# Token blocks and latents' weights first, whole-row transfers, logits inside the first gate product

### What does this kernel compute?

```
b = _layernorm(x)                                   # 4 x 256 x 512
q = b @ Wq.T                                        # 32 heads of 128
lat = interleaved(b @ Wk_down.T, b @ Wv_down.T)     # 8 x 64: the latents
k, v = k_half(lat) @ Wk_up.T, v_half(lat) @ Wv_up.T # 8 heads of 128, each used by 4 of q's
o = softmax(causal(q k.T / sqrt(128))) v
x = x + _layernorm(o @ Wo.T)
f = _layernorm(x)
combine = top 2 of softmax(f @ gate_w.T), scaled to the sum 1
y = shared expert (512 wide) + sum over 16 experts (128 wide) of combine * down(silu(gate) * up)
x = x + _layernorm(y)
```

### Which lines change?

Both token blocks are loaded first, then the latents' weights and those of the first query group, each chunk in one transfer; the order of the chunks is changed. Both blocks' statistics are computed before either is normed, and both are transposed before the first product. Latents are computed before the first query product, and the small steps behind are put in another order on each engine. In the feed-forward part the logits are computed between the two halves of the first gate product, each half of the float32 transpose is copied right behind its high part, and the shift of x1 by the mean comes after the second expert is chosen. The cut pieces keep their sizes.

```diff
--- before.py
+++ after.py
@@ -48,7 +48,7 @@
 
 def weight_stream():
 
-    stream = [("q", 0), ("lat", 0), ("q", 1), ("k", 0), ("v", 0)]
+    stream = [("lat", 0), ("q", 0), ("k", 0), ("q", 1), ("v", 0)]
     for i in range(NG):
         stream += [("o", j) for j in PROJECTED[i][0] + PROJECTED[i][1]]
         if i + 2 < NG:
@@ -97,7 +97,7 @@
 
 TO_CUT = [("o", i) for i in range(NG - 3)] + [("o", NG - 2), ("gu", 0), ("gu", 2)]
 FFN_TO_CUT = [("gu", 3)] + [("dn", u) for u in range(1, PAIRS - 2)] + [("dn", PAIRS - 1)] * 2
-WARM_START, WARM_FIRST, WARM_MIDDLE = 9, 15, 11
+WARM_START, WARM_FIRST, WARM_MIDDLE = 9, 10, 11
 
 
 def build_program(nc, x, mask_in, w_q, w_lat, w_k, w_v, w_o, w_gate, w_gu, w_dn, out):
@@ -198,7 +198,6 @@
         x_landed = [sem(f"x_landed{i}") for i in range(2)]
         mask_landed = sem("mask_landed")
         gate_landed = sem("gate_landed")
-        first_landed = [[sem(f"first_landed{c}_{q}") for q in range(4)] for c in range(BY_QUARTERS)]
         raw_landed = [sem(f"raw_landed{i}") for i in range(RAW_SLOTS)]
         whole_landed = {what: sem(f"{what}_landed") for what in WHOLE}
         out_stored = sem("out_stored")
@@ -226,13 +225,10 @@
         y_centred, y_added = sem("y_centred"), sem("y_added")
 
 
-        def landed(c, q):
-
-            if c < len(first_landed):
-                return first_landed[c][q], 16
+        def landed(c):
+
             n = RING_AT[c]
-            slot = n % RAW_SLOTS
-            return raw_landed[slot], 16 * (n // RAW_SLOTS + (slot >= len(first_landed)))
+            return raw_landed[n % RAW_SLOTS], 16 * (n // RAW_SLOTS + 1)
 
         def used_up(c):
 
@@ -274,14 +270,9 @@
                 cols = quarters(c) * QUARTER
                 sp.dma_start(raw[slot][:, 0:cols], dram[what][i]).then_inc(raw_landed[slot], 16)
 
-            sp.dma_start(x_in[0][:], x[0:P]).then_inc(x_landed[0], 16)
-            for c in range(len(first_landed)):
-                for q in range(4):
-                    at = slice(q * QUARTER, (q + 1) * QUARTER)
-                    sp.dma_start(raw[c][:, at], dram[STREAM[c][0]][0][:, at]).then_inc(first_landed[c][q], 16)
-                    if c == 0 and q == 0:
-                        sp.dma_start(x_in[1][:], x[P:2 * P]).then_inc(x_landed[1], 16)
-            for c in range(len(first_landed), len(STREAM)):
+            for t in range(2):
+                sp.dma_start(x_in[t][:], x[t * P:(t + 1) * P]).then_inc(x_landed[t], 16)
+            for c in range(len(STREAM)):
                 chunk(c)
                 if c == AT["k", 0]:
                     sp.dma_start(mask[:], mask_in).then_inc(mask_landed, 16)
@@ -485,21 +476,18 @@
             pe.wait_ge(consts_ready, 1)
             keep_warm(WARM_START)
             turn_x(0)
+            turn_x(1)
             keep_warm(WARM_FIRST)
-            queries(0, (0, 1))
-            turn_x(1)
-            queries(0, (2, 3))
             latents()
+            queries(0)
+            early_keys(0)
             turn_queries(0)
-
+            early_keys(1)
+            scores(0)
+            early_keys(2)
+            early_keys(3)
             queries(1)
-            early_keys(0)
-            scores(0)
-
-            early_keys(1)
-            early_keys(2)
             values(0)
-            early_keys(3)
             values(1)
             turn_queries(1)
 
@@ -581,8 +569,8 @@
 
             turn_x1()
             gate_up(0, (0, 1))
+            logits()
             gate_up(0, (2, 3))
-            logits()
             for u in range(PAIRS):
                 if u + 1 < PAIRS:
                     gate_up(u + 1, range(CH))
@@ -678,30 +666,28 @@
 
             dve.wait_ge(x_landed[0], 16)
             stats(X0, x_in[0][:])
-            normalise(xn[0], x_in[0], X0, 2)
-            xT_low(0)
-            cut(1)
             dve.wait_ge(x_landed[1], 16)
             stats(X1, x_in[1][:])
-            cut(1)
+            normalise(xn[0], x_in[0], X0, 2)
             normalise(xn[1], x_in[1], X1, 1)
+            xT_low(0)
+            xT_low(1)
+            cut(6)
+            odd_latents(0)
+            odd_latents(1)
             cut(2)
-            xT_low(1)
+            odd_latents(2)
+            odd_latents(3)
             nc.vector.tensor_scalar(x_in[0][:], x_in[0][:], mean_var[:, X0, 0:1], None,
                                     ALU.subtract).then_inc(x_centred, 1)
-            cut(pieces_to(("lat", 0)) - n_cut[0])
-            odd_latents(0)
-            odd_latents(1)
-            cut(pieces_to(("q", 1)) - n_cut[0])
-            odd_latents(2)
-            odd_latents(3)
+            cut(2)
             dve.wait_ge(mask_landed, 16)
             row_max(0)
             normalise_probs(0)
+            cut(1)
             v_low(0)
             cut(1)
             v_low(1)
-            cut(1)
 
 
             for i in range(NG):
@@ -739,10 +725,11 @@
             stats(R, x1[:])
             for half in range(2):
                 cs = slice(2 * half, 2 * half + 2)
+                dve.wait_ge(x1T_done, half + 1)
                 low(xT_hi_done, 3 + half, xT_lo[:, cs, 0:OWN],
                     bank_x1[half].rearrange("p (c q) -> p c q", c=2), xT_hi[:, cs, 0:OWN], xT_lo_done)
 
-            cut(2)
+            cut(1)
 
             def route():
 
@@ -794,8 +781,6 @@
 
             dve.wait_ge(rstd_done, R + 1)
             route()
-
-            nc.vector.tensor_scalar(x1[:], x1[:], mean_var[:, X0, 0:1], None, ALU.add).then_inc(x1_shifted, 1)
             for u in range(PAIRS):
                 todo = pieces_to(FFN_TO_CUT[u]) - n_cut[0]
                 if u < PAIRS - 1:
@@ -813,6 +798,8 @@
                                                         op0=ALU.mult, op1=ALU.add))
                     choose(top2, second, left)
                     combine()
+
+                    nc.vector.tensor_scalar(x1[:], x1[:], mean_var[:, X0, 0:1], None, ALU.add).then_inc(x1_shifted, 1)
                     todo = ahead
                 cut(todo - ahead)
 
@@ -845,7 +832,7 @@
 
                 for c, q in PIECES[n_cut[0]:n_cut[0] + n]:
                     n_cut[0] += 1
-                    act.wait_ge(*landed(c, q))
+                    act.wait_ge(*landed(c))
                     if RING_AT[c] >= CUT_SLOTS:
                         act.wait_ge(*used_up(CUT[RING_AT[c] - CUT_SLOTS]))
                     copy(cut_piece(cut_hi, c, q), raw_piece(c, q)).then_inc(hi_done, 1)
@@ -908,27 +895,27 @@
 
 
             xT_high(0)
-            cut(4)
             xT_high(1)
-            cut(pieces_to(("lat", 0)) - n_cut[0])
-            q_out(0)
+            cut(6)
             even_latents(0)
             even_latents(1)
-            cut(pieces_to(("q", 1)) - n_cut[0])
+            cut(2)
             even_latents(2)
             even_latents(3)
+            q_out(0)
+            k_out(0)
             q_turn_out(0)
+            k_out(1)
+            cut(2)
+            k_out(2)
+            k_out(3)
+            exponentials(0)
             q_out(1)
-            k_out(0)
-            k_out(1)
-            exponentials(0)
-            k_out(2)
+            cut(1)
             v_high(0)
-            k_out(3)
             cut(1)
             v_high(1)
             q_turn_out(1)
-            cut(1)
 
 
             for i in range(NG):
@@ -962,12 +949,10 @@
 
             cut(2)
             for half in range(2):
-                high(turn_mm, 3 + half, xT_hi[:, 2 * half:2 * half + 2, 0:OWN],
-                     bank_x1[half].rearrange("p (c q) -> p c q", c=2), xT_hi_done)
-
-            for half in range(2):
-                high(xT_lo_done, 3 + half, x1T[:, 2 * half:2 * half + 2, :],
-                     bank_x1[half].rearrange("p (c q) -> p c q", c=2), x1T_done)
+                two = bank_x1[half].rearrange("p (c q) -> p c q", c=2)
+                high(turn_mm, 3 + half, xT_hi[:, 2 * half:2 * half + 2, 0:OWN], two, xT_hi_done)
+                copy(x1T[:, 2 * half:2 * half + 2, :], two).then_inc(x1T_done, 1)
+
             act.wait_ge(router_step, NE + 2)
 
             act.wait_ge(rstd_done, R + 1)
```

### What did one profiled run look like?

The page is one execution under the profiler, slowest core; times in us unless marked ns, Lnnn a source line. Parts: engine busy times, 40 slices in busy tenths (PEclk is TensorE's granted clock), DMA queues, the critical chain, the costliest instruction groups (busy, mean ns, idle before and its releaser), DMA issues.

```text
span 162.7 us, 2489 instructions; the slowest of 8 cores (162.0 to 163.0 us)
## 1 busy us (share of the span) xinstructions
PE 151.9 (93%) x830; PEld 126.4 (78%) x830; DVE 135.2 (83%) x319; ACT 114.8 (71%) x211; POOL 3.5 (2%) x12
## 2 busy tenths in 40 slices
PE   6977998999999999999999999999999999999980
PEld 6855986678677678878888888786868888888870
DVE  2568681469799799999989899999699999999944
ACT  3157472789799789889798988984446877777600
POOL 1110000000000000000000000011000000000001
PEclk9999999999999999999999999999999999999999
DMA  5699999999998646776776547377309199996001
GB/s 82 55 335 392 331 315 324 319 336 330 324 332 256 234 143 234 248 266 244 252 254 220 181 121 261 106 290 250 141 16 319 53 296 308 288 316 214 0 0 64
DMA packets 7355, 36.81 MB, mean 226 GB/s; under 512 B 944, under 2 KB 1328, under 8 KB 3888
## 3 DMA queue, kind: packets, MB, share of 16 engines
q1 hardware_dynamic: 7200, 36.54, 69.4%
q10 hardware_dynamic: 144, 0.13, 0.2%
HBM read 36.41 MB, written 0.26 MB: 225 GB/s over the span
## 4 chain that ended last, share of the span: by engine, by line
PE 67%; DVE 17%; ACT 5%; DMA 5%; issue 3%; SPq 1%; DVEq 0%; ACTq 0%
DVE cut_lo L603 9%; PE psQ L322 6%; PE psQ L323 5%; PE psQ L326 5%; DMA raw<-w_q 5%; PE psS L322 5%; PE psS L326 5%; PE psS L323 5%; PE psS L435 4%; PE psW L422 3%; ACT cut_hi L842 3%; PE psS L434 2%; PE psW L322 2%; PE psT L397 2%; PE psW L323 2%
## 5 line engine op out<-in xcount | busy, mean ns | idle before, releaser
L603 DVE TENSOR_TENSOR cut_lo<-raw,cut_hi 128x1024 fp32r<-128x1024 f32 (+1 forms) x68 | 76.3, 1157 | 6.1 <-ACT cut_hi L842 5.8
L842 ACT ACTIVATE cut_hi<-raw 128x1024 fp32r<-128x1024 f32 (+1 forms) x68 | 65.2, 1006 | 3.4 <-DMA raw<-w_q 2.7
L896 ACT ACTIVATE probs<-probs,nmax 128x128 f32<-128x128 f32 (+1 forms) x32 | 14.2, 445 | 3.3 <-DVE nmax L662 3.0
L322 PE MATMUL psS<-cut_hi,xT_hi 128*128 128x512 f32 x40 | 16.1, 402 | 0.1
L323 PE MATMUL psS<-cut_lo,xT_hi 128*128 128x512 f32 x40 | 15.8, 395 | 0.0
L326 PE MATMUL psS<-cut_hi,xT_lo 128*128 128x512 f32 x40 | 15.5, 396 | 0.0
L322 PE MATMUL psQ<-cut_hi,xT_hi 128*128 128x512 f32 x32 | 12.9, 404 | 1.1 <-DVE cut_lo L603 1.0
L322 PE MATMUL psW<-cut_hi,o_hi 128*128 128x512 f32 x32 | 13.2, 411 | 0.4 <-issue 0.4
L323 PE MATMUL psQ<-cut_lo,xT_hi 128*128 128x512 f32 x32 | 12.6, 395 | 0.0
L323 PE MATMUL psW<-cut_lo,o_hi 128*128 128x512 f32 x32 | 12.6, 394 | 0.0
L326 PE MATMUL psQ<-cut_hi,xT_lo 128*128 128x512 f32 x32 | 12.6, 394 | 0.0
(11 more groups left out here) (155 smaller groups left out, 309.5 us busy)
## 6 DMA issues: line engine op xcount, KB each, us to landing
raw<-w_gu SPq DMA_DIRECT2D x10, 1024.0 KB, 6.4
raw<-w_o SPq DMA_DIRECT2D x8, 1024.0 KB, 7.0
raw<-w_q SPq DMA_DIRECT2D x7, 1024.0 KB, 18.3
raw<-w_dn SPq DMA_DIRECT2D x10, 512.0 KB, 6.0
raw<-w_q SPq DMA_DIRECT2D x4, 256.0 KB, 8.5
raw<-w_lat SPq DMA_DIRECT2D x4, 256.0 KB, 8.0
w_k_raw<-w_k SPq DMA_DIRECT2D x1, 1024.0 KB, 12.8
w_v_raw<-w_v SPq DMA_DIRECT2D x1, 1024.0 KB, 15.8
```

The lines of the kernel that those rows point to most:

```text
L322: nc.tensor.matmul(dst, hi_l, hi_r, start=start and n == 0, stop=False)
L603: nc.vector.tensor_tensor(cut_piece(cut_lo, c, q), raw_piece(c, q), fp(cut_piece(cut_hi, c, q)), ALU.subtract).then_inc(cut_done, 1)
L842: return nc.scalar.activation(dst, src, ACT.Copy)
L896: nc.scalar.activation(p, p, ACT.Exp, bias=nmax[:, i:i + 1], accum_out=rsum[:, i:i + 1]).then_inc(exp_done, 1)
```

### How fast was the old version?

| | |
|---|---|
| median of 3 runs | 165.37 us (164.81 to 165.92) |
| profiled execution | 165.44 us |
| its span, slowest core | 163.0 us |
| spans of the eight cores | 162.0 to 163.0 us |
| granted TensorE clock, by core | 0.993 to 1.0 |
| TensorE busy | 151.9 us, 93% |
| VectorE busy | 135.2 us, 83% |
| ScalarE busy | 114.8 us, 71% |
| moved by DMA | 36.81 MB, mean 226 GB/s |
| chain that ended last | PE 67%, DVE 17%, ACT 5%, DMA 5% |

### Did it help?

Faster: a run takes 1.4% less time than it did.

| | before | after |
|---|---|---|
| median of 4 runs | 165.64 us | 163.81 us |
| profiled execution | 165.44 us | 163.20 us |
| its span, slowest core | 163.0 us | 160.3 us |
| TensorE busy | 151.9 us, 93% | 152.0 us, 95% |
| VectorE busy | 135.2 us | 135.0 us |

The ratio of the times is 0.9863, with a 95% interval of 0.9814 to 0.9912: the change makes the kernel about 1.4% faster, 2.3 us. One of the four runs of the changed kernel, at 179.96 us, fell in a disturbed stretch: it is in the median of the table, but not in the ratio, and the other three have a median of 163.20 us. Timed again on another occasion the changed kernel had 162.87 us against 165.88, ratio 0.9838 (0.9789 to 0.9886).

A forecast was written before the change was run, and what follows sets the result against it. TensorE, almost always busy before the attention loop, was taken to pass its start and gaps on to the end. 165.4 - 1.5 (front) - 0.4 (feed-forward) = 163.5, leaned to 163.3 us; range 161.6 to 165.4, 8 chances in 10.

The forecast's parts named there:

- faster by over 1%: Whole kernel: the outcome given chance 0.55, against 0.34 for within 1% and 0.11 for slower by over 1%.
- 1.57 MB have landed at 11.1 us: Front: token blocks and latents' chunk land by 11.1 us; cuts of 1.3 us put the first latent product at 12.4.
- whole rows would land sooner: First loads: whole rows may land sooner than the old rates say; reason to lean slightly below 163.5 us.
- The front saves 0.8 us: Ahead of the attention loop: 12.4 + 5.9 + 3.0 + 13.0 = 34.3 us against 35.1, so 0.8 us saved.
- some 0.7 us by keys placed where TensorE waited: Front: key products fill places where TensorE waited for copies, an estimated 0.7 us more, 1.5 in all.
- It is carried to the end: Attention loop: all weights have long landed, so the front's 1.5 us saving passes on to the end.
- The logits' place: Feed-forward part: logits come about 1.4 us sooner, but TensorE idles only 0.36 us there; counted as 0.4 us.
- the moved row shift would cost nothing: Feed-forward part: the row shift leaves VectorE's path before the hidden transposes; counted as nothing.
- The way to the other side: Front: TensorE idles 8.6 to 12.4 us, falls to half pace, latents take 3 to 4 us more: 167.3 us.

### Why was the prediction right?

The main cause of the measured outcome is the new order of the work ahead of the attention loop. TensorE starts its first product 1.4 us later than before (12.0 us instead of 10.6), but then works without a stop and reaches the loop 2.4 us sooner (32.7 us instead of 35.1), and this distance is carried unchanged through the loop. These are the slowest cores; in the mean of the eight it starts 1.0 us later and reaches the loop 2.9 us sooner. With the new loads alone, in the old order of work, the kernel took 168.3 us against 167.4; with the feed-forward part alone 165.6 against 165.9; with the front alone (new loads and new order, old feed-forward part) 166.2 against 167.4, where a lower clock took some of it back; the whole change 162.9 against 165.9.

Forecast was 163.3 us, between 161.6 and 165.4, and faster by over 1% as the likeliest case; measured 163.8 us, ratio 0.986. The steps:

- *1.57 MB have landed at 11.1 us by the old rates, and the first latent product starts at 12.4 us.* It had landed at 10.5 us and the product started at 12.0. Right within 0.4 us, but partly by luck, as two errors nearly cancel: the rates were higher than before (1.57 MB had passed at 8.5 us), and the chunk shared them with transfers issued behind it. That whole rows would land sooner also held for the first 10 us (149 and 208 GB/s in the first two slices, 82 and 55 before), but it isn't a cause: with the first two chunks in quarters again the changed kernel was as fast (165.7 us, against 166.2 on the same chip for the new front alone with whole rows).
- *The front saves 0.8 us by this, and some 0.7 us by keys placed where TensorE waited: 1.5 us.* The way is right, the term is too small: it measures 2.4 us. Of the 0.9 us between, 0.4 are the first product (12.0 instead of 12.4), 0.2 the first query product, which takes 2.8 us and not the 3.0 taken from the second one, which had a stop ahead of it, and 0.3 the work behind, from the keys to the loop, which takes 12.0 us where 13.0 less 0.7 was reckoned: the wait before the scores (0.55 us) is gone, and the second query product and the scores are 0.23 and 0.15 us shorter with no stop ahead of them, which no list of waits shows.
- *It is carried to the end, as no one waits for weights in the loop.* Right: 2.41 us at the loop's start, 2.41 us behind the loop.
- *The logits' place brings 0.4 us.* It brings 0.5 us at the first hidden transposes and 0.2 us in the end; alone its ratio was 0.9986 (0.9960 to 1.0012). That the moved row shift would cost nothing was wrong: it now stands ahead of the third pair's hidden product, and that pair comes 0.17 us later.
- *The way to the other side: fillers end at 8.6 us, then idle time and half pace, 167.3 us.* It did not happen. The working took each filler for one product of 0.12 us; each is recorded as two, so ten are 20. On the slowest core they ran partly at the slow pace (3.43 us) and lasted until 11.75 us; on core 0 they took 2.40 us, and the 1.25 us of idle time behind them left the pace at 0.12 us. But the mechanism is real. With the fillers left out, the slowest core stood idle for 3.56 us and its next 21 products were still at half pace, 2.1 us lost, and on another core, which had been at full pace, the granted clock went from 1.00 to 0.50 in the course of 3.26 us of idle time.
- *What no step foresaw: the granted clock.* In the profiles that the forecast rests on it stood at 1.00. On another chip it fell to 0.81 for about 15 us at a time, with the new front from about 18 us and on the slowest core again from 43 us, with the old order of work once from about 35 us. There the new front alone gained 0.8% (0.9922), where the whole change had 1.4% and 1.6% at full clock. That the new front draws more of it is seen in the mean clock of the cores there: 0.983 in the kernel before, 0.985 with the new loads alone, 0.970 with the new front alone. Why is open, and the whole change did not run there.

### What carries over to other kernels?

Look for the stretch, not for the first instruction: an engine that starts later but has all its operands in order can finish sooner than one that starts at once and stops four times; add up start and length of the stretch in both orders. On an engine that takes its work in order, an operation whose operand has landed must not stand behind one that waits for a later transfer; larger transfers make this worse, so change the order of work first and the transfers with it. Fillers are to last until the wait ends, and are counted by their pace at that time; an earlier start by denser work can be partly taken back by a lower granted clock, so time such a change on more than one chip.

### What did the runs show of the hardware?

- On two occasions the granted clock was 1.00 on all cores from 10 to 150 us; on a third, on another chip than the second, it fell to 0.81 for spells of up to 15 us with the same kind of program and came back to 1.00 with TensorE as busy as before. Cores of one die differed: two stood at 0.81 from 45 to 55 us, two at 1.00. The kernel before took 165.6 and 165.9 us on the former, 167.4 us on the latter.
- In the course of 3.26 us of idle time the granted clock of a core went from 1.00 to 0.50, at 9.1 us where the idle time began at 8.1, and the products behind ran at half pace (0.21 us for 256 columns, then 0.12 us). On a core of another execution 1.25 us of idle time left the pace as it was. A core that had been at half pace from the start showed 1.00 in that row all the same, so the pace is to be read from the products too.
- A transfer asked for first can be complete late: on the slowest core, with 1.6 MB passed at 9.75 us, the first quarter of 0.26 MB behind 0.52 MB of tokens had just landed (9.8 us), as late as a whole chunk of 1.05 MB in rows of 8 KB (9.9 us). This varies from core to core: in the same execution other cores cut the first quarter from 8.3 us on.
